# A two-layer transformer kernel on eight cores: narrow score units first in layer 1's linear attention, other banks for turned keys and gathers, marks turned inside group 3

## Chip, cores and metric

One Trainium2 chip, eight cores. Each core runs the same program on one of eight sequences (512 tokens of 128 values) and shares nothing with the others. The metric is the device time in microseconds of the slowest core. TensorE's two clock levels are 1.2 and 2.4 GHz; the profile gives the granted clock as a share of the higher.

## What is computed

Layer 0 (softmax attention with 16 heads, and a gated mixing layer) is not touched by the change. Layer 1 normalizes the result and adds a linear attention and a mixture of experts:

```python
phi_q = feature_map(q, gamma, beta)          # all products of pairs of the 16 normed values of a head
phi_k = feature_map(k, gamma, beta)
kv_cum = cumsum(phi_k[..., :, None] * v[..., None, :], axis=2)
num = einsum('bhtf,bhtfd->bhtd', phi_q, kv_cum)
den = einsum('bhtf,bhtf->bht', phi_q, cumsum(phi_k, axis=2))[..., None] + EPS
y = (num / den) @ Wo.T

scores_t = swapaxes(softmax(einsum('bsd,ed->bse', x, router_w)), 1, 2)
gate_vals, sel_idx = top_k(scores_t, 129)    # per expert, over the 512 tokens
h = gelu(tokens @ w1 + b1)
out[sel_idx] += (h @ w2 + b2) * gate_vals
```

Since the products of pairs are those of a squared dot product, the kernel works the attention out as (q . k)^2 for every pair of tokens, masked to the causal half.

## The kernel before

Everything is written out by hand: each engine has its list of instructions in program order, and semaphores join them. PS is the PSUM tensor with eight banks of 512 columns.

The 16 heads of layer 1 are worked in four groups of four (GROUPS, HPG). The 512 tokens are four key tiles of 128, and for causality key tile t is multiplied with the queries from 128 t on only: 512, 384, 256 and 128 columns. For each group:

- `norm(g)` (VectorE) scales the projections in banks 0 to 3 into PN; `turn_features(u)` (TensorE) turns them, keys for even u and queries for odd u, into the bank that `feature_bank(u)` names (6 and 7 for the first two, else 5); `features(u)` (ScalarE) copies them out to KF and QF.
- `scores(k)` (TensorE) makes one unit of scores, k = 4 g + i. `unit(k)` says which: i = 0 is tile 0 and i = 2 is tile 1, each with all four heads in banks 0 to 3; i = 1 and i = 3 are tiles 2 and 3 of two heads in banks 6 and 7. The latter are called narrow here, as they have 768 columns where tile 0 has 2048 and tile 1 has 1536.
- `square(k)` (ScalarE) squares a unit into A0 or A1, and frees its banks: `scores(k)` waits for the squares up to unit k - 2.
- GpSimd multiplies the diagonal block of each tile by the causal mask (`masked`), in a loop over the groups and tiles.
- `outputs(g, t)` (TensorE) multiplies tile t of A by the values and sums up in bank 4; `copy_outputs(g)` (ScalarE) copies the sum to ND; `turn_outputs(g)` and `divide(g)` follow. The outputs of group g - 1 stand between the scores of group g.

FIRST_WINDOW and SECOND_WINDOW name the features turned in the first and second half of a group.

The choice of tokens runs beside it. TensorE turns the gates' split (SPLIT) into bank 4; VectorE copies half of it to LEFT and sorts it (`sort_halves`, 17 rounds), finds the limit and writes OVER; ScalarE copies the scores to SCT (`sct_copied`). TensorE turns OVER (`turn_marks`) and counts the marks (`count_marks`) in bank 5; VectorE makes the one-hot tiles G (`one_hot`) of three lots of experts; TensorE gathers the tokens with them (`gather`, banks LOT_BANKS), and the experts follow (`hidden`, `expert_out`).

`keep_busy` issues matmuls whose result nobody reads: WARM_SCORES (2) of them stand ahead of the first scores and WARM_GROUP (6) at the end of group 0.

Of the kernel before, what the change touches and what calls it, by code (L numbers as in the profile page):

```python
# [22 lines left out]
TILES = S // P  # L23
# [17 lines left out]
WARM_ROUTER = 4  # L41
WARM_SCORES = 2
WARM_GROUP = 6
RING = 3
# [808 lines left out]
def layer1(nc, whole, PS, ident, causal, CONST, X1, XS, XH2, XL2, WVO1, WVRH, WVRL, WQKH, WQKL, WARM,  # L853
# [4 lines left out]
    PER_GROUP = 4  # L858
    FIRST_WINDOW = (2,), (5,), (7,), ()
    SECOND_WINDOW = (), (6,), (), ()  # L860
    UNITS1 = GROUPS * PER_GROUP
    WIDE = CAPACITY + CAPACITY % 2
    LOTS = (0, 3), (3, 6), (6, 8)
    LOT_BANKS = 2, 3, 7
    LOT_OF = {e: q for q, (a, b) in enumerate(LOTS) for e in range(a, b)}
# [7 lines left out]
    with ExitStack() as st:  # L873
# [94 lines left out]
        def unit(k):  # L968

            g, i = divmod(k, PER_GROUP)  # L970
            return (g, SPANS[2], slice(i - 1, i + 1), 6) if i % 2 else (g, SPANS[i // 2], slice(0, HPG), 0)

        def feature_bank(u):
            return 6 + u if u < 2 else 5

# [21 lines left out]
        def tensor(pe):  # L997
            def turn_features(u):

                if u == 0:  # L1000
                    pe.wait_ge(cleared, 4)
                if u % 2 == 0:
                    pe.wait_ge(pj_normed, u // 2 + 1)
                if u == 2:
                    pe.wait_ge(v_copied, TILES)
                elif u > 2:
                    pe.wait_ge(feats_out, u)
                for t in range(TILES):
                    last = nc.tensor.transpose(PS[:, feature_bank(u), cols(t)],  # L1009
                                               PN[:, t, u, :, :].rearrange("p h f -> p (h f)"), ident[:])  # L1010
                last.then_inc(feats_turned, 1)

            def scores(k):

                g, tiles, heads, bank = unit(k)
                if k == 0:
                    pe.wait_ge(pj_normed, GROUPS)
                if k % PER_GROUP == 0:
                    pe.wait_ge(feats_out, 2 * g + 2)
                if k >= 2:  # L1020
                    pe.wait_ge(sq_done, k - 1)
                a = 0
                for t in tiles:
                    for i, h in enumerate(range(HPG)[heads]):
                        rows = slice(SLOT * h, SLOT * (h + 1))
                        last = nc.tensor.matmul(PS[:, bank + i, a:a + S - P * t], KF[rows, g, cols(t)], QF[rows, g, P * t:S],  # L1026
                                                start=True, stop=True)
                    a += S - P * t
                last.then_inc(sc1_ready, 1)

            def outputs(g, t):

                if t == 0:
                    if g == 0:
                        pe.wait_ge(v_copied, TILES)
                        pe.wait_ge(sct_copied, 1)
                    else:
                        pe.wait_ge(nd_copied, g)
                pe.wait_ge(masked, TILES * g + t + 1)
                for i in range(HPG):  # L1040
                    last = nc.tensor.matmul(PS[SLOT * i:SLOT * (i + 1), 4, P * t:S], V1[:, t, HPG * g + i, :],  # L1041
                                            A[g % 2][:, i, at[t]:at[t + 1]], start=(t == 0),
                                            stop=(t == TILES - 1), skip_group_check=True)
                if t == TILES - 1:
                    last.then_inc(nd_ready, 1)

            def turn_outputs(g):
                pe.wait_ge(nd_copied, g + 1)
                if g == 0:
                    pe.wait_ge(places_copied, 1)  # L1050
                elif g == 1:
                    pe.wait_ge(sq_done, UNITS1)
                else:
                    pe.wait_ge(divided, g - 1)
                for t in range(TILES):
                    last = nc.tensor.transpose(PS[:, 5 + g % 2, cols(t)], ND[:, g % 3, cols(t)], ident[:])
                last.then_inc(nd_turned, 1)
# [32 lines left out]
            def gather(q):  # L1090

                a, b = LOTS[q]
                if q == 0:
                    pe.wait_ge(xs_split, 1)
                pe.wait_ge(sq_done, UNITS1 - 1 if q < 2 else UNITS1)
                pe.wait_ge(g_ready, q + 1)
# [7 lines left out]
            def hidden(e):  # L1104

                if e == 0:
                    pe.wait_ge(w_in, 32 * E)
                pe.wait_ge(xt_copied, max(LOT_OF[e] + 1, min(e, 1) * 2))
                if e >= 2:
# [79 lines left out]
            last.then_inc(sc_turned, 1)  # L1189
            pe.wait_ge(feats_out, 1)  # L1190
            keep_busy(nc, PS, WQKH[:, 0, :], WQKH[:].rearrange("p f n -> p (f n)"), WARM_SCORES, 6)
            for g in range(GROUPS):
                k = PER_GROUP * g
                scores(k)
                if g == 1:
                    turn_features(4)
                if g == GROUPS - 1:
                    count_marks()
                scores(k + 1)
                if g:  # L1200
                    outputs(g - 1, 0)
                    outputs(g - 1, 1)
                for u in FIRST_WINDOW[g]:
                    turn_features(u)
                scores(k + 2)
                scores(k + 3)
                if g == 0:
                    turn_features(3)
                    pe.wait_ge(sct_copied, 1)
                    keep_busy(nc, PS, WQKH[:, 0, :], WQKH[:].rearrange("p f n -> p (f n)"), WARM_GROUP, 4)  # L1210
                if g:
                    outputs(g - 1, 2)
                    outputs(g - 1, 3)
                for u in SECOND_WINDOW[g]:
                    turn_features(u)
                if g == 2:
                    turn_marks()
            gather(0)
# [50 lines left out]
        def scalar(act):  # L1269
# [73 lines left out]
            for k in range(UNITS1):  # L1343
                g, i = divmod(k, PER_GROUP)
                square(k)
                if k == 2:
                    features(3)
                if k == 4:
                    features(4)
                if k == 0:  # L1350
                    act.wait_ge(left_copied, 1)
                    nc.scalar.activation(SCT[:], PS[0:E, 4, :], ACT.Copy).then_inc(sct_copied, 1)
                if i == 1:
                    for u in FIRST_WINDOW[g]:
                        features(u)
# [23 lines left out]
        def vector(dve):  # L1379
# [154 lines left out]
            last.then_inc(sc_ready, 1)  # L1534
            for g in range(2, GROUPS):
                norm(g)
            dve.wait_ge(sc_turned, 1)
            nc.vector.tensor_copy(LEFT[:], PS[0:SLOT + E, 4, 0:S // 2]).then_inc(left_copied, 1)
            dve.wait_ge(left_copied, 1)
            sort_halves()  # L1540
# [50 lines left out]
        def gpsimd(pool):  # L1591
# [20 lines left out]
            for g in range(GROUPS):  # L1612
                for t in range(TILES):
                    pool.wait_ge(sq_done, PER_GROUP * g + (1, 3, 4, 4)[t])
                    diagonal = A[g % 2][:, :, at[t]:at[t] + P]
                    nc.gpsimd.tensor_tensor(diagonal, diagonal, causal[:].unsqueeze(1).broadcast_to([P, HPG, P]),  # L1616
                                            ALU.mult).then_inc(masked, 1)
# [52 lines left out]
```

## Time and profile before

| | |
|---|---|
| Time, median of 2 runs | 195.49 us (195.47 to 195.52) |
| Time of the profiled execution | 195.21 us |
| Span of its slowest core (core 2) | 193.5 us |
| Spans of the eight cores | 192.5 to 193.5 us |
| TensorE (PE) busy | 184.9 us (96%) |
| VectorE (DVE) busy | 146.5 us (76%) |
| ScalarE (ACT) busy | 128.8 us (67%) |
| GpSimd (POOL) busy | 71.2 us (37%) |

Times in the trace run from the span's start on core 2. PE is a matmul, PEld a weight load beside it. In the timeline consecutive instructions of one line are merged: start, duration, engine, line, operation, output<-input, count, and in brackets the idle time in front and what ended it. An fp32 matmul is two records, so an x8 row is four matmuls of the program. Matmuls overlap, so a record is a little longer than the time for which it keeps the engine from the next.

### The profile page before, as it was taken

What the parts mean: (1) busy time and instruction counts of PE and PEld (TensorE: products, weight loads), DVE (VectorE), ACT (ScalarE), POOL (GpSimd) and SP (SyncE); (2) the same over time, 40 slices, a digit from 0 to 9 for tenths busy, and PEclk for the clock granted to TensorE, in tenths of its full rate; (3) what the DMA queues carried; (4) which work ended last, traced back from release to release, by engine and by line L of the source; (5) the groups of instructions that cost most, each with busy time, mean ns of one, the idle gap of its engine ahead of it and who ended that gap; (6) DMA issues with size and microseconds to landing.
All of it is one profiled execution on the core that took longest, in us unless ns stands there. A gap on an engine that the chain in (4) does not pass through costs nothing.

```text
span 193.5 us, 4323 instructions; the slowest of 8 cores (192.5 to 193.5 us)
## 1 busy us (share of the span) xinstructions
PE 184.9 (96%) x1635; PEld 122.8 (63%) x1635; DVE 146.5 (76%) x321; ACT 128.8 (67%) x287; POOL 71.2 (37%) x80
## 2 busy tenths in 40 slices
PE   6899999999999999999999999997999999999994
PEld 6766663565564755646558466855555666898983
DVE  2677785798897988978787677999999384568653
ACT  3378877488577785775847555879889962574650
POOL 6089990020000000000600820249957854399200
PEclk9999999999999999999999999999999999999998
DMA  3780001503204050150500900000670000745001
GB/s 96 200 318 5 0 0 33 136 2 76 91 23 144 1 144 22 34 133 3 154 12 28 219 30 2 0 5 3 176 261 0 3 0 3 217 92 126 6 3 54
DMA packets 8101, 13.81 MB, mean 71 GB/s; under 512 B 1536, under 2 KB 2304, under 8 KB 8080
## 3 DMA queue, kind: packets, MB, share of 16 engines
q1 hardware_dynamic: 8080, 13.53, 24.9%
q8 instruction: 13, 0.21, 0.4%
q14 instruction: 8, 0.07, 0.1%
HBM read 13.20 MB, written 0.32 MB: 70 GB/s over the span
## 4 chain that ended last, share of the span: by engine, by line
PE 77%; DVE 9%; ACT 6%; DMA 3%; issue 2%; SPq 0%; ACTq 0%; DVEq 0%
PE PS L427 13%; PE PS L385 10%; PE PS L399 9%; PE PS L1026 6%; PE PS L1041 5%; PE PS L1124 4%; PE PS L1112 4%; DMA WRAW<-w_qkv 3%; DVE NMAX L706 3%; PE PS L447 3%; ACT PR L606 2%; PE PS L1099 2%; PE PS L1009 2%; PE PS L1143 2%; PE PS L565 2%
## 5 line engine op out<-in xcount | busy, mean ns | idle before, releaser
L606 ACT ACTIVATE PR<-PS,NMAX 128x512 f32<-128x512 f32 x64 | 43.4, 684 | 23.0 <-DVE NMAX L706 22.9
L706 DVE TENSOR_REDUCE NMAX<-PS 128x2 f32<-128x1024 f32 x32 | 39.0, 1221 | 1.2
L385 PE MATMUL PS<-QK 64*128 64x512 f32 x192 | 30.1, 418 | 0.1
L717 DVE COPY PT<-PS 128x512 f32<-128x512 f32 x32 | 22.0, 687 | 9.8 <-PE PS L399 9.8
L399 PEld LDWEIGHTS PS<-ident,PR 64*128 64x128 f32 x512 | 18.6, 139 | 17.0 <-issue 14.7
L427 PE MATMUL PS<-PT,V 128*64 128x512 f32 x112 | 27.3, 605 | 0.7 <-DVE PT L717 0.4
L399 PE MATMUL PS<-ident,PR 64*128 64x64 f32 x512 | 22.8, 228 | 0.6 <-ACT PT L614 0.6
L1616 POOL TENSOR_TENSOR A<-A,causal 128x512 f32<-128x512 f32 x16 | 20.0, 1281 | 6.4 <-ACT A L1282 6.4
L1282 ACT ACTIVATE A<-PS 128x768 f32<-128x768 f32 (+2 forms) x16 | 19.2, 1235 | 4.3 <-PE PS L1026 4.1
L614 ACT ACTIVATE PT<-PS 128x512 f32<-128x512 f32 x32 | 19.2, 599 | 2.7 <-PE PS L399 2.6
L340 POOL TENSOR_TENSOR KEY<-KEY 128x512 f32<-128x512 f32 x1 | 1.0, 1042 | 51.1 <-DVE KEY L804 51.1
L385 PEld LDWEIGHTS PS<-QK 64*128 64x128 f32 x192 | 16.1, 188 | 2.2 <-issue 0.9
L427 PEld LDWEIGHTS PS<-PT,V 128*64 128x64 f32 x112 | 6.8, 136 | 13.7 <-issue 12.2
L1026 PE MATMUL PS<-QF,KF 32*128 32x512 f32 (+3 forms) x128 | 14.3, 458 | 1.0 <-ACT A L1282 1.0
L1298 ACT ACTIVATE HG<-PS,CONST 128x129 f32<-128x129 f32 x32 | 9.1, 369 | 8.7 <-PE PS L1112 8.6
L1622 POOL TENSOR_SCALAR ONE<-POS,SLOT 128x512 fp32r<-128x512 f32 x6 | 12.5, 2098 | 6.1 <-DMA POS<-place_scratch 6.1
L71 DVE TENSOR_TENSOR QK<-PS,QK 128x512 fp32r<-128x512 f32 x16 | 10.9, 687 | 5.0 <-ACT QK L596 4.9
L606 ACT ACTIVATION_READ_ACCUMULATOR PR<-PS,NMAX 128x1 f32 x64 | 12.7, 199 | 0.0
L1026 PEld LDWEIGHTS PS<-QF,KF 32*128 32x128 f32 x128 | 8.4, 184 | 6.0 <-ACT A L1282 2.2
L596 ACT ACTIVATE QK<-PS 128x512 fp32r<-128x512 f32 x16 | 9.5, 596 | 3.2 <-PE PS L67 2.9
L1041 PE MATMUL PS<-A,V 128*32 128x512 f32 (+3 forms) x128 | 10.5, 439 | 0.0
L1124 PE MATMUL PS<-HG,W2F 128*128 128x129 f32 x64 | 8.5, 275 | 0.0
(278 smaller groups left out, 344.5 us busy)
## 6 DMA issues: line engine op xcount, KB each, us to landing
W1F<-w SPq DMA_DIRECT2D x8, 256.0 KB, 4.1
W2F<-w SPq DMA_DIRECT2D x8, 256.0 KB, 4.4
GT<-gate_scratch SPq DMA_DIRECT2D x8, 256.0 KB, 6.0
POS<-place_scratch SPq DMA_DIRECT2D x8, 256.0 KB, 3.8
RT<-inverse_scratch SPq DMA_DIRECT2D x14, 128.0 KB, 3.5
WRAW<-w_qkv SPq DMA_DIRECT2D x2, 384.0 KB, 8.4
WRAW<-w_qkv SPq DMA_DIRECT2D x1, 512.0 KB, 7.9
WO<-w_o SPq DMA_DIRECT2D x1, 512.0 KB, 8.7
```

The lines of the kernel that those rows point to most:

```text
L385: last = nc.tensor.matmul(PS[:, 2 * (c % 2) + s, :], QK[half, r, 0, qp, cols(i)], QK[half, r, 1, kp, :], start=(qp == 1), stop=(kp == 1))
L399: last = nc.tensor.transpose(PS[:, 4 + r, a:a + DH], PR[rows, c % 2, s, cols(t)], ident[rows, rows])
L427: last = nc.tensor.matmul(PS[HALVES[s], 6, :], V[:, t, h * DH:(h + 1) * DH], PT[n % 2][:, s, t, :], start=(t == 0), stop=(t == TILES - 1), ...
L606: last = nc.scalar.activation(PR[:, c % 2, s, :], PS[:, 2 * (c % 2) + s, :], ACT.Exp, bias=NMAX[:, c % 2, s:s + 1], accum_out=RSUM[:, c // ...
L614: nc.scalar.activation(turned_half(n, i, 1), PS[:, 5, :].rearrange("p (k q) -> p k q", q=DH), ACT.Copy).then_inc(tb_copied, 1)
L706: nc.vector.tensor_reduce(NMAX[:, c % 2, :], PS[:, b:b + 2, :], AX.X, ALU.max, negate=True).then_inc(max_ready, 1)
L717: nc.vector.tensor_copy(turned_half(n, i, 0), PS[:, 4, :].rearrange("p (k q) -> p k q", q=DH)).then_inc(ta_copied, 1)
L1026: last = nc.tensor.matmul(PS[:, bank + i, a:a + S - P * t], KF[rows, g, cols(t)], QF[rows, g, P * t:S], start=True, stop=True)
L1041: last = nc.tensor.matmul(PS[SLOT * i:SLOT * (i + 1), 4, P * t:S], V1[:, t, HPG * g + i, :], A[g % 2][:, i, at[t]:at[t + 1]], start=(t == ...
L1124: last = nc.tensor.matmul(PS[:, 4, 0:CAPACITY], W2F[:, e, cols(j)], HG[:, e % 2, j, 0:CAPACITY], start=(j == 0), stop=(j == HT - 1))
L1282: nc.scalar.activation(A[g % 2][:, heads, a:b], PS[:, bank:bank + heads.stop - heads.start, 0:b - a], ACT.Square, scale=FEAT ** -0.5).then ...
L1616: nc.gpsimd.tensor_tensor(diagonal, diagonal, causal[:].unsqueeze(1).broadcast_to([P, HPG, P]), ALU.mult).then_inc(masked, 1)
```

## The change

Within a group the units change places: i = 0 and 2 are now the narrow ones (banks 6 and 7), i = 1 is tile 0 and i = 3 is tile 1 (banks 0 to 3). The outputs and masks follow it with TILE_ORDER: tiles 0, 2, 3, 1. In group 0 the first three units stand ahead of all turns, features 2 and 3 are turned after them, feature 3 in bank 4, feature 4 at the end of group 0. All eight filler matmuls go. On VectorE the copy to LEFT stands between norm(2) and norm(3), and the wait for all norms stands at unit 1. The marks are turned in group 3 behind its first unit and counted behind its second. The first two gathers go to banks 6 and 7 in place of 2 and 3, with the waits that go with it.

```diff
-WARM_SCORES = 2
-WARM_GROUP = 6
-    FIRST_WINDOW = (2,), (5,), (7,), ()
+    FIRST_WINDOW = (), (5,), (7,), ()
+    TILE_ORDER = 0, 2, 3, 1
-    LOT_BANKS = 2, 3, 7
+    LOT_BANKS = 6, 7, 7
...
             g, i = divmod(k, PER_GROUP)
-            return (g, SPANS[2], slice(i - 1, i + 1), 6) if i % 2 else (g, SPANS[i // 2], slice(0, HPG), 0)
+            return (g, SPANS[i // 2], slice(0, HPG), 0) if i % 2 else (g, SPANS[2], slice(i, i + 2), 6)
 
         def feature_bank(u):
-            return 6 + u if u < 2 else 5
+            return 6 + u if u < 2 else 4 if u == 3 else 5
...
-                elif u > 2:
-                    pe.wait_ge(feats_out, u)
+                elif u == 3:
+                    pe.wait_ge(sct_copied, 1)
+                elif u > 3:
+                    pe.wait_ge(feats_out, u - 1 if u == 4 else u)
...
-                if k == 0:
+                if k == 1:
                     pe.wait_ge(pj_normed, GROUPS)
...
-            def outputs(g, t):
-
-                if t == 0:
+            def outputs(g, j):
+
+                t = TILE_ORDER[j]
+                if j == 0:
                     if g == 0:
                         pe.wait_ge(v_copied, TILES)
-                        pe.wait_ge(sct_copied, 1)
+                        pe.wait_ge(feats_out, 4)
                     else:
                         pe.wait_ge(nd_copied, g)
-                pe.wait_ge(masked, TILES * g + t + 1)
+                pe.wait_ge(masked, TILES * g + j + 1)
...
             last.then_inc(sc_turned, 1)
-            pe.wait_ge(feats_out, 1)
-            keep_busy(nc, PS, WQKH[:, 0, :], WQKH[:].rearrange("p f n -> p (f n)"), WARM_SCORES, 6)
             for g in range(GROUPS):
                 k = PER_GROUP * g
                 scores(k)
-                if g == 1:
-                    turn_features(4)
                 if g == GROUPS - 1:
-                    count_marks()
+                    turn_marks()
                 scores(k + 1)
+                if g == GROUPS - 1:
+                    count_marks()
                 if g:
                     outputs(g - 1, 0)
                     outputs(g - 1, 1)
                 for u in FIRST_WINDOW[g]:
                     turn_features(u)
                 scores(k + 2)
+                if g == 0:
+                    turn_features(2)
+                    turn_features(3)
                 scores(k + 3)
                 if g == 0:
-                    turn_features(3)
-                    pe.wait_ge(sct_copied, 1)
-                    keep_busy(nc, PS, WQKH[:, 0, :], WQKH[:].rearrange("p f n -> p (f n)"), WARM_GROUP, 4)
+                    turn_features(4)
...
-                if g == 2:
-                    turn_marks()
...
                 square(k)
-                if k == 2:
-                    features(3)
-                if k == 4:
-                    features(4)
                 if k == 0:
                     act.wait_ge(left_copied, 1)
                     nc.scalar.activation(SCT[:], PS[0:E, 4, :], ACT.Copy).then_inc(sct_copied, 1)
+                if k in (1, 2, 4):
+                    features((2, 3, 4)[k // 2])
...
-            for g in range(2, GROUPS):
-                norm(g)
+            norm(2)
             dve.wait_ge(sc_turned, 1)
             nc.vector.tensor_copy(LEFT[:], PS[0:SLOT + E, 4, 0:S // 2]).then_inc(left_copied, 1)
+            norm(3)
...
-                for t in range(TILES):
-                    pool.wait_ge(sq_done, PER_GROUP * g + (1, 3, 4, 4)[t])
+                for t in TILE_ORDER:
+                    pool.wait_ge(sq_done, PER_GROUP * g + (2, 4, 3, 3)[t])
```

TensorE from the turned gates (SPLIT) to the first units of group 1. QF and KF are features, so their rows are scores: 512 columns is tile 0, 384 tile 1, 256 with 128 a narrow unit; PN rows are turned features, WQKH rows fillers. Before:

```order
L1188 MATMUL PS<-ident,SPLIT 8x128 x2
L77 MATMUL PS<-WQKH 128x512 x2
L1026 MATMUL PS<-QF,KF 128x512 x4
L1026 MATMUL PS<-QF,KF 128x256 x2
L1026 MATMUL PS<-QF,KF 128x128 x2
L1009 MATMUL PS<-ident,PN 128x128 x4
L1026 MATMUL PS<-QF,KF 128x384 x4
L1026 MATMUL PS<-QF,KF 128x256 x2
L1026 MATMUL PS<-QF,KF 128x128 x2
L1009 MATMUL PS<-ident,PN 128x128 x4
L77 MATMUL PS<-WQKH 128x512 x6
L1026 MATMUL PS<-QF,KF 128x512 x4
```

And now:

```order
L1194 MATMUL PS<-ident,SPLIT 8x128 x2
L1027 MATMUL PS<-QF,KF 128x256 x2
L1027 MATMUL PS<-QF,KF 128x128 x2
L1027 MATMUL PS<-QF,KF 128x512 x4
L1027 MATMUL PS<-QF,KF 128x256 x2
L1027 MATMUL PS<-QF,KF 128x128 x2
L1010 MATMUL PS<-ident,PN 128x128 x8
L1027 MATMUL PS<-QF,KF 128x384 x4
L1010 MATMUL PS<-ident,PN 128x128 x4
L1027 MATMUL PS<-QF,KF 128x256 x2
L1027 MATMUL PS<-QF,KF 128x128 x2
L1027 MATMUL PS<-QF,KF 128x512 x4
```

Both fillers are gone, a third unit stands ahead of the turns, and a turn more stands ahead of group 1.

TensorE from the end of group 2 into group 3; OVER rows turn the marks, SELR rows count them, A rows are outputs. Before:

```order
L1041 MATMUL PS<-A,V 32x128 x4
L1064 MATMUL PS<-ident,OVER 128x8 x4
L1026 MATMUL PS<-QF,KF 128x512 x4
L1074 MATMUL PS<-SELR,CR 128x8 x4
L1077 MATMUL PS<-SELR,CR 128x48
L1077 MATMUL PS<-SELR,CR 128x32
L1077 MATMUL PS<-SELR,CR 128x16
L1079 MATMUL PS<-SELR,CR 128x64
L1026 MATMUL PS<-QF,KF 128x256 x2
L1026 MATMUL PS<-QF,KF 128x128 x2
```

And now:

```order
L1043 MATMUL PS<-A,V 32x384 x4
L1027 MATMUL PS<-QF,KF 128x256 x2
L1027 MATMUL PS<-QF,KF 128x128 x2
L1066 MATMUL PS<-ident,OVER 128x8 x4
L1027 MATMUL PS<-QF,KF 128x512 x4
L1076 MATMUL PS<-SELR,CR 128x8 x4
L1079 MATMUL PS<-SELR,CR 128x48
L1079 MATMUL PS<-SELR,CR 128x32
L1079 MATMUL PS<-SELR,CR 128x16
L1081 MATMUL PS<-SELR,CR 128x64
```

A narrow unit stands ahead of the marks now, and tile 0 still stands between their turning and their counting.

VectorE from the reciprocal of the gates' sums to the sort (PN rows are norms, the MAX row is the sort's first). Before:

```order
L1530 RECIPROCAL LX<-LX 128x4
L1532 TENSOR_TENSOR SPLIT<-LG,LX 128x2x8 x2
L1446 TENSOR_TENSOR PN<-PS,VAR 128x4x8x16 x2
L1538 COPY LEFT<-PS 40x256
L1385 MAX TOPS<-LEFT 40x8
```

And now:

```order
L1531 RECIPROCAL LX<-LX 128x4
L1533 TENSOR_TENSOR SPLIT<-LG,LX 128x2x8 x2
L1447 TENSOR_TENSOR PN<-PS,VAR 128x4x8x16
L1538 COPY LEFT<-PS 40x256
L1447 TENSOR_TENSOR PN<-PS,VAR 128x4x8x16
L1386 MAX TOPS<-LEFT 40x8
```

The last norm has moved behind the copy, between it and the sort.

## Rows read from the trace of the kernel before

**Rows 1.** The page: busy time over the span, and TensorE's granted clock in 40 slices
```profile
PE 184.9 (96%) x1635; PEld 122.8 (63%) x1635; DVE 146.5 (76%) x321; ACT 128.8 (67%) x287; POOL 71.2 (37%) x80
...
PEclk9999999999999999999999999999999999999998
```

**Rows 2.** TensorE's waits, 118 us to the end: us in total, times, longest
```profile
PE PS L1026 <- ACT A L1282: 1.0, 2, 0.8
```

**Rows 3.** Timeline, TensorE, group 0: start, duration, what, xcount [idle before <-releaser]
```profile
128.80 0.38 PE L1188 MATMUL PS<-ident,SPLIT 128*8 128x128 f32 x2
128.94 0.70 PE L77 MATMUL PS<-WQKH 128*128 128x512 f32 x2
129.61 1.78 PE L1026 MATMUL PS<-QF,KF 32*128 32x512 f32 x16
...
135.17 1.63 PE L77 MATMUL PS<-WQKH 128*128 128x512 f32 x6
136.73 1.14 PE L1026 MATMUL PS<-QF,KF 32*128 32x512 f32 x8
```

**Rows 4.** Timeline, ScalarE, group 0 and the first output copy
```profile
130.82 1.88 ACT L1282 ACTIVATE A<-PS 128x2048 f32<-128x2048 f32 x1 [1.43 <-PE PS L1026]
132.60 0.56 ACT L1352 ACTIVATE SCT<-PS 8x512 f32<-8x512 f32 x1
133.07 0.78 ACT L1282 ACTIVATE A<-PS 128x768 f32<-128x768 f32 x1
133.76 0.76 ACT L1273 ACTIVATE KF<-PS,CONST 128x512 f32<-128x512 f32 x1
134.42 1.42 ACT L1282 ACTIVATE A<-PS 128x1536 f32<-128x1536 f32 x1
...
144.50 0.60 ACT L1289 ACTIVATE ND<-PS 128x512 f32<-128x512 f32 x1
```

**Rows 5.** Timeline, VectorE: norms, copy to sort, end of the choice, one-hot tiles
```profile
128.28 1.28 DVE L1446 TENSOR_TENSOR PN<-PS,VAR 128x512 f32<-128x512 f32 x2
129.47 0.41 DVE L1538 COPY LEFT<-PS 40x256 f32<-40x256 f32 x1
...
149.57 0.47 DVE L1409 TENSOR_SCALAR OVER<-SCT,LIMIT 8x512 f32<-8x512 f32 x1
...
154.49 4.62 DVE L1465 TENSOR_TENSOR G<-IOTA,PS 128x1560 fp32r<-128x1560 f32 x3
```

**Rows 6.** Timeline, TensorE, groups 1 and 2
```profile
137.80 0.66 PE L1009 MATMUL PS<-ident,PN 128*128 128x128 f32 x4
138.39 0.92 PE L1026 MATMUL PS<-QF,KF 32*128 32x256 f32 x8
139.24 1.71 PE L1041 MATMUL PS<-A,V 128*32 128x512 f32 x16
...
144.35 1.78 PE L1026 MATMUL PS<-QF,KF 32*128 32x512 f32 x16
```

**Rows 7.** Timeline, TensorE, group 3: marks turned, and the first gather
```profile
150.59 0.41 PE L1064 MATMUL PS<-ident,OVER 8*128 8x8 f32 x4
...
158.00 0.41 PE L1099 MATMUL PS<-G,XSL 128*128 128x390 f32 x1 [0.18 <-issue]
```

**Rows 8.** Timeline, GpSimd: the masks of group 0 and the first of group 1
```profile
135.35 6.23 POOL L1616 TENSOR_TENSOR A<-A,causal 128x512 f32<-128x512 f32 x5
```

**Rows 9.** Timeline, TensorE: the opening fillers
```profile
1.60 4.89 PE L77 MATMUL PS<-ident 128*128 128x128 f32 x28 [1.60 <-POOL ident L287]
```

**Rows 10.** TensorE's opening fillers by shape, 3.5 to 4.5 us: xcount | busy, mean ns
```profile
L77 PE MATMUL PS<-ident 128*128 128x128 f32 x6 | 1.5, 421 | 0.0
```

**Rows 11.** The same fillers, 5.5 to 6.6 us
```profile
L77 PE MATMUL PS<-ident 128*128 128x128 f32 x9 | 1.2, 275 | 0.0
```

**Rows 12.** Stretches at the end: length; busy PE, PEld, DVE, ACT, POOL; granted clock, DMA share, GB/s
```profile
191.00:192.00 1.00, 0.00 (x0) 0.00 (x0) 0.23 (x1) 0.00 (x0) 0.00 (x0) 1.00 0.26 90
192.00:193.00 1.00, 0.00 (x0) 0.00 (x0) 0.00 (x0) 0.00 (x0) 0.00 (x0) 0.75 0.51 172
```

More of the change, by code:

```diff
@@ L1029, in scores @@
                 last.then_inc(sc1_ready, 1)
-            def outputs(g, t):
-                if t == 0:
+            def outputs(g, j):
+                t = TILE_ORDER[j]
+                if j == 0:
                     if g == 0:
                         pe.wait_ge(v_copied, TILES)
-                        pe.wait_ge(sct_copied, 1)
+                        pe.wait_ge(feats_out, 4)
                     else:
                         pe.wait_ge(nd_copied, g)
-                pe.wait_ge(masked, TILES * g + t + 1)
+                pe.wait_ge(masked, TILES * g + j + 1)
                 for i in range(HPG):
                     last = nc.tensor.matmul(PS[SLOT * i:SLOT * (i + 1), 4, P * t:S], V1[:, t, HPG * g + i, :],
-                                            A[g % 2][:, i, at[t]:at[t + 1]], start=(t == 0),
-                                            stop=(t == TILES - 1), skip_group_check=True)
-                if t == TILES - 1:
+                                            A[g % 2][:, i, at[t]:at[t + 1]], start=(j == 0),
+                                            stop=(j == TILES - 1), skip_group_check=True)
+                if j == TILES - 1:
                     last.then_inc(nd_ready, 1)
@@ L1051, in turn_outputs @@
                 elif g == 1:
-                    pe.wait_ge(sq_done, UNITS1)
+                    pe.wait_ge(xt_copied, 1)
                 else:
@@ L1094, in gather @@
                     pe.wait_ge(xs_split, 1)
-                pe.wait_ge(sq_done, UNITS1 - 1 if q < 2 else UNITS1)
+                if q < 2:
+                    pe.wait_ge(sq_done, UNITS1 - 1)
+                else:
+                    pe.wait_ge(xt_copied, 2)
                 pe.wait_ge(g_ready, q + 1)
@@ L1107, in hidden @@
                     pe.wait_ge(w_in, 32 * E)
+                    pe.wait_ge(sq_done, UNITS1)
                 pe.wait_ge(xt_copied, max(LOT_OF[e] + 1, min(e, 1) * 2))
@@ L1194, in tensor @@
                 scores(k)
-                if g == 1:
-                    turn_features(4)
+                if g == GROUPS - 1:
+                    turn_marks()
+                scores(k + 1)
                 if g == GROUPS - 1:
                     count_marks()
-                scores(k + 1)
                 if g:
```

## Prediction, made before the changed kernel was run

> **What bounds the kernel now.** I read the page first: TensorE is busy for 184.9 us of the 193.5 and its granted clock is at 9 or more tenths, the higher level of 2.4 GHz, in all slices but the last [rows 1]. Such a kernel gets shorter only where TensorE stands idle, does work that isn't needed, or runs at the lower clock. The list of TensorE's waits from layer 1 on gives the idle time: 1.0 us in two pieces, both before scores and both for ScalarE's squares of group 0 [rows 2]. TensorE's timeline shows the work that isn't needed: two fillers ahead of the scores and six at the end of group 0 [rows 3]. From 136.73 to the first gather at 158.00 the only gap is 0.18 us of issue [rows 3, 7]. So the edit can win at most the 1.0 us of idle time and what the fillers hold up, the six being 1.56 us from start to next start (136.73 - 135.17) and the two 0.43 (129.61 - 129.18, where the work ahead of them ends). Then I read the three engines that feed TensorE here: ScalarE (squares, features), VectorE (the choice of tokens) and GpSimd (masks) [rows 4, 5, 8].
>
> **Durations that I use.** A record overlaps the next one by some 0.09 us, so there are two figures: how long the engine is held, and when the result can be used. TensorE: the unit of tile 0 holds it 1.07 us before a transpose (137.80 - 136.73), 0.86 before another unit (1.78 in one record with a narrow unit, less 0.92), and its square can start 1.17 after it does (between its 1.14 and the 1.21 from 129.61 to the square at 130.82); a narrow unit holds it 0.85 (139.24 - 138.39), result after 0.92, and I take the same for the unit of tile 1, which has as many columns per head; four transposes 0.59 (138.39 - 137.80) [rows 3, 4, 6]. ScalarE: square of tile 0 held 1.78, result 1.88; narrow square 0.69 and 0.78; features 0.66 and 0.76; square of tile 1 1.33 and 1.42; copy of the scores 0.47 and 0.56 [rows 4]. I add 0.04 us for a hand-over, the gaps of this size between a result and the work that it releases.
>
> **Group 0, replayed in the new order.** The transposes of the split gates end at 129.18 (128.80 + 0.38) [rows 3].
> - Narrow unit 0 starts at 129.18 instead of 129.61: it needs neither the two fillers nor the norms, since its banks 6 and 7 are not the norms' banks. ScalarE squares it from 130.12 and copies the scores from 130.82.
> - Unit 1 (tile 0) needs norm(3). VectorE now copies LEFT first, from 129.20 to 129.61 (0.41), and norm(3) takes 0.64 (half of the 1.28 for two) to 130.25 [rows 5]. TensorE waits 0.4 us. Unit 1 runs from 130.25, and its square from 131.42 to 133.30.
> - From there ScalarE is solid: features(2) 133.20 to 133.86, square 2 to 134.55, features(3) to 135.21 (usable 135.32), square 3 to 136.54 (usable 136.64), square 4, features(4) to 137.9.
> - TensorE under it: narrow unit 2 ends at 132.0 and the turns of 2 and 3 at 133.1; unit 3 waits for square 1 until 133.35 (0.3 us); turn 4 ends at 134.8; unit 4 of group 1 waits for features(3) until 135.36 (0.6); unit 5 waits for square 3 until 136.68 (0.7).
>
> Nothing in this is filler, but the four waits add up to 2.0 us, twice the idle time of before. Unit 5 starts at 136.68 where unit 4 started at 136.73 in the profile of before: what is won up to here is work done ahead, four transposes (0.59) and one narrow unit (0.85), plus 0.05, together 1.49 us.
>
> **Groups 1 and 2.** The same instructions in another order; I look for a new wait. The masks of group 0 start when GpSimd is free, at 135.35, and take 1.25 each (6.23 for five) [rows 8]: ready at 136.6, 137.85, 139.1, 140.35. Outputs of tile 0 and tile 2 start at 137.75, those of tiles 3 and 1 at 141.3: covered, the nearest one (the second mask) by some 0.7 us. Square 5 runs from 137.9 and is usable at 139.8, unit 7 wants it at 140.4: covered by 0.6. In group 2 the like is square 9, usable at 146.55, wanted by unit 11 at 147.3: covered by 0.7. ScalarE's work in a group is 4.49 for squares, 1.32 for two features and 0.50 for a copy of outputs, 6.3 us, against TensorE's 6.24 in group 2 (150.59 - 144.35) [rows 4, 6, 7]. The two are level, so a slip on ScalarE would show.
>
> The Trainium skill says in TensorEngine Tiling (Array Packing), PSUM Bottleneck, that packing small matmuls speeds TensorE up but not the emptying of PSUM, which may become the limit. The trace agrees in group 0, where both waits of before are for squares [rows 2].
>
> **Group 3.** Before, from unit 4 to the turning of the marks TensorE needed 150.59 - 136.73 = 13.86 us. From unit 5 on it is 13.86 less 0.59 (turn 4) less 0.85 (unit 4) plus 0.85 (unit 12, now ahead of the marks), 13.27, so TensorE is there at 136.68 + 13.27 = 149.95 [rows 3, 6, 7]. The marks need OVER, which ended at 149.57 + 0.47 = 150.04 before [rows 5]. The sort in front of it is one chain on VectorE, which now starts behind norm(3), at 130.25 instead of 129.88 (129.47 + 0.41): 0.37 late. OVER is there at 150.41, and TensorE waits 0.46 us in the middle of group 3. That is the term that cuts the gain: VectorE's chain, not TensorE, sets the time here.
>
> Behind it TensorE had 158.00 - 150.59 = 7.41 us up to the gather; without one narrow unit, already done, 6.56 [rows 6, 7]. The one-hot tiles: the first was ready 1.54 (a third of 4.62) behind 154.49, at 156.03, so 5.44 us after the marks began to turn; it follows the same steps now, and 5.44 is less than 6.56, so it is in time by 1.1 us. The banks 6 and 7 for the gathers cost nothing, as square 14 is over about 1 us before. The gather starts at 150.43 + 6.56 = 156.99 instead of 158.00: **1.01 us earlier**.
>
> **Behind the gather** TensorE is without a wait for another engine until its last us in [rows 2]; the copies, the placing DMA and the gates hang on the gathers or on TensorE's transposes and move with them, and the gates' own DMAs start earlier, with the copy of the scores (131.4 against 133.16). I take the 1.01 us through to the end whole. The profiled execution took 195.21 us (span 193.5) and the median of the runs is 195.49; 195.49 - 1.01 is **194.5 us**.
>
> **The rivals.**
> - *The marks are no bound.* If the sort isn't late, or TensorE arrives behind OVER, the gather starts at 149.95 + 6.56 = 156.51: 1.49 us gained, **194.0 us**. Against it: the choice is one uninterrupted chain of fixed length, and OVER would have to be 0.46 us earlier than its rows say. Chance 0.08.
> - *A slip on ScalarE or of the masks.* ScalarE has 6.3 us of work against 6.24, and its chain in group 0 has no slack. A slip of up to 0.46 us in front of the marks costs nothing, being inside TensorE's wait; a slip of 1 us leaves 0.5 us of gain, **195.0 us**. Chance 0.14.
> - *The clock falls: slower than before.* The six fillers run where TensorE would wait. Now it waits 2.0 us in four pieces between 129.8 and 136.7 with no filler. The price is in the kernel's first us: TensorE began at 1.6 us, and the same filler matmul took 421 ns between 3.5 and 4.5 us and 275 ns from 5.5 us on [rows 9 to 11]; the slow stretch was 2.9 to 3.9 us long, so at half rate 1.5 to 1.9 us of work is late, say 1.7. In front of the marks 0.46 of it is hidden: 194.5 + 1.2 = 195.7. Behind them all of it counts: 196.2. So **195.7 to 196.2 us**, slower than before by up to 0.7, and it decides as soon as more than 1.5 us is lost ahead of the marks. Against it: the longest new wait is 0.7 us, and before one of 0.8 [rows 2] passed with the granted clock at its higher level [rows 1]; at the end of the kernel the clock was still 1.00 in the us from 191, with TensorE idle, and fell in the one from 192 [rows 12]. For it: eight cores, and the slowest counts. Chance 0.20.
> - That the change does nothing is part of the second: waits that take up all 1.49 us.
>
> The Trainium skill, Perfetto Trace Analysis, Matmul Optimizations, says that TensorE scales its power with its use, so matmuls should be back to back; by that rule taking fillers away is the wrong way, and the result is the third rival's. The trace of before holds its clock through a similar wait, which is why I leave it at 0.20.
>
> **How the numbers follow.** Forecast as worked out: 0.58. The likeliest is 194.5. Below it lies the 194.0 of the first rival, above it 195.0 and 195.7 to 196.2. The range 193.9 to 196.1 takes in all four but for the worst of the clock. A measurement of this kernel can tell about 2% from no change, which is 3.9 us. Faster by that would need more than all idle time and fillers, 1.0 + 1.56 + 0.43 = 3.0 us: 0.01. Slower by it needs the clock to fall more than twice: 0.02. Within 2%: 0.97.
>
> **What would show it.** Right: in group 0 waits of about 0.4, 0.3, 0.6 and 0.7 us, for a norm, square 1, features(3) and square 3; one wait of about 0.5 us for OVER in group 3; no wait for a mask or a one-hot tile; the gather about 1.0 us earlier after allowing for where layer 1 starts; granted clock 1.00. Wrong: TensorE arriving behind OVER, a sort that starts at its old time, a granted clock under 1.00 between 129 and 158, or a wait for masks in group 1.

## The result, and the profile after

| | before | changed |
|---|---|---|
| Time, median | 195.31 us (10 runs) | 193.96 us (11 runs) |
| Ratio to before | | 0.9927, 95% interval 0.9909 to 0.9946 |
| Profiled execution | 195.21 us | 193.50 us |
| Span of its slowest core | 193.5 us | 191.8 us (core 6) |

The kernel is 1.4 us faster (195.49 x 0.0073; the interval is 1.1 to 1.8), where 1.0 us was forecast, and its time lies at the lower end of the range, not in its middle. In some executions of the kernels told of below some of the cores had a lower granted clock for nearly the whole kernel, whatever the kernel; these timings are left out, so some kernels have no ratio and are read by distances in the trace, on the other cores. Of the page, the busy time and the clock, which answer to [rows 1]:

```profile
PE 183.5 (96%) x1627; PEld 121.6 (63%) x1627; DVE 146.1 (76%) x321; ACT 129.2 (67%) x287; POOL 72.2 (38%) x80
...
PEclk9999999999999999999999999999999999999999
```

TensorE's granted clock is at its higher level in every slice. Its waits from layer 1 on, as in [rows 2] (us in total, times, longest):

```profile
PE PS L1027 <- ACT A L1285: 0.7, 2, 0.4
PE PS L1027 <- ACT QF L1276: 0.5, 1, 0.5
PE PS L1010 <- DVE PN L1447: 0.4, 1, 0.4
PE PS L1027 <- DVE PN L1447: 0.3, 1, 0.3
```

The wait for PN at L1010 is the one ahead of the first turned features, which both kernels have (0.4 us in each). The others are the four that were forecast: a norm, two squares, features(3). They add up to 1.5 us of idle record time (2.0 forecast). No wait of a matmul for a mask, for OVER or for the gather stands in the list. The wait for OVER stands with TensorE's weight loads, ahead of the marks:

```profile
PEld PS L1066 <- DVE OVER L1410: 0.2, 1, 0.2
```

TensorE's timeline on core 6, which answers to [rows 3, 7]:

```profile
128.63 0.38 PE L1194 MATMUL PS<-ident,SPLIT 128*8 128x128 f32 x2
128.94 0.92 PE L1027 MATMUL PS<-QF,KF 32*128 32x256 f32 x8
130.12 1.79 PE L1027 MATMUL PS<-QF,KF 32*128 32x512 f32 x16 [0.26 <-DVE PN L1447]
...
133.26 0.93 PE L1027 MATMUL PS<-QF,KF 32*128 32x384 f32 x8 [0.32 <-ACT A L1285]
...
135.30 0.92 PE L1027 MATMUL PS<-QF,KF 32*128 32x256 f32 x8 [0.53 <-ACT QF L1276]
136.64 1.14 PE L1027 MATMUL PS<-QF,KF 32*128 32x512 f32 x8 [0.42 <-ACT A L1285]
...
149.04 0.92 PE L1027 MATMUL PS<-QF,KF 32*128 32x256 f32 x8
150.00 0.34 PE L1066 MATMUL PS<-ident,OVER 8*128 8x8 f32 x3
...
156.24 0.44 PE L1104 MATMUL PS<-G,XSL 128*128 128x390 f32 x1
```

Each core starts layer 1 at its own time, so I count from the start of the last transposes of the gates (128.80 on core 2 before, 128.63 on core 6 now). Counted so, all eight cores agree within 0.02 us:

| from the gates' last transposes, us | before | forecast | changed |
|---|---|---|---|
| start of unit 5 | (unit 4: 7.93) | 7.88 | 8.01 |
| marks begin to turn | 21.79 | 21.63 | 21.37 |
| first gather | 29.20 | 28.19 | 27.61 |
| from the gather to the last matmul's end | 32.76 | 32.76 | 32.79 |

The gain at the gather is 1.6 us instead of 1.0, and nothing of it is given back behind.

VectorE and GpSimd, which answer to [rows 5, 8]:

```profile
129.05 0.42 DVE L1538 COPY LEFT<-PS 40x256 f32<-40x256 f32 x1 [0.26 <-PE PS L1194]
129.39 0.67 DVE L1447 TENSOR_TENSOR PN<-PS,VAR 128x512 f32<-128x512 f32 x1
129.99 0.41 DVE L1386 MAX8 TOPS<-LEFT 40x8 f32<-40x256 f32 x1
...
148.01 0.28 DVE L1405 TENSOR_TENSOR BOTH<-TOPS,TURNED 8x128 f32<-8x128 f32 x1
...
148.76 1.19 DVE L1410 TENSOR_SCALAR OVER<-SCT,LIMIT 8x512 f32<-8x512 f32 x1
```

```profile
146.63 1.27 POOL L1617 TENSOR_TENSOR A<-A,causal 128x512 f32<-128x512 f32 x1 [1.30 <-ACT A L1285]
148.40 3.92 POOL L1617 TENSOR_TENSOR A<-A,causal 128x512 f32<-128x512 f32 x3 [0.50 <-ACT A L1285]
```

OVER took 1.19 us (0.47 before), and BOTH, a few steps ahead of it, 0.28. BOTH fell between two masks, of which one ended at 147.90 (146.63 + 1.27) and the next began at 148.40; OVER fell beside that next one. Before, on core 2, BOTH was the long one, and the masks on GpSimd ended (148.96) just ahead of its end (149.11):

```profile
147.96 1.15 DVE L1404 TENSOR_TENSOR BOTH<-TOPS,TURNED 8x128 f32<-8x128 f32 x1
```

```profile
143.99 4.97 POOL L1616 TENSOR_TENSOR A<-A,causal 128x512 f32<-128x512 f32 x4 [2.41 <-ACT A L1282]
```

### The profile page after: what moved, and what is told of

The parts are those of the page before. It is cut to its first block, busy times and chain, and to the rows that moved or that the text cites. A ratio compares the mean times of both kernels' runs of the same rounds, so it can differ in the third digit from the quotient of the medians.

```text
span 191.8 us, 4306 instructions; the slowest of 8 cores (190.9 to 191.8 us)
## 1 busy us (share of the span) xinstructions
PE 183.5 (96%) x1627; PEld 121.6 (63%) x1627; DVE 146.1 (76%) x321; ACT 129.2 (67%) x287; POOL 72.2 (38%) x80
## 4 chain that ended last, share of the span: by engine, by line
PE 81%; DVE 8%; ACT 7%; issue 2%; POOL 0%; ACTq 0%; POOLq 0%; DVEq 0%
PE PS L425 13%; PE PS L383 10%; PE PS L397 9%; PE PS L1027 5%; PE PS L1043 5%; PE PS L75 4%; PE PS L1130 4%; PE PS L1118 4%; DVE NMAX L704 3%; PE PS L445 3%; ACT PR L604 2%; PE PS L1104 2%; ACT A L1285 2%; PE PS L1149 2%; PE PS L563 2%; PE PS L63 2%
## 5 line engine op out<-in xcount | busy, mean ns | idle before, releaser
L1623 POOL TENSOR_SCALAR ONE<-POS,SLOT 128x512 fp32r<-128x512 f32 x6 | 13.1, 2203 | 7.3 <-DMA POS<-place_scratch 7.3
L1027 PE MATMUL PS<-QF,KF 32*128 32x256 f32 (+3 forms) x128 | 14.3, 459 | 1.5 <-ACT A L1285 0.7
L1027 PEld LDWEIGHTS PS<-QF,KF 32*128 32x128 f32 x128 | 7.8, 184 | 4.9 <-ACT A L1285 2.1
L75 PE MATMUL PS<-ident 128*128 128x128 f32 x38 | 7.2, 371 | 1.6 <-POOL ident L285 1.6
```

Source lines behind the costliest of these rows:

```text
L75: nc.tensor.matmul(PS[:, bank, 0:x.shape[1]], w, x, start=True, stop=True)
```

## The experiments

All runs are measured by the same two distances, from the last transposes of the gates to the marks and to the first gather. Values are those of the cores whose clock stayed at the higher level; others are named. The new order of the units by itself was not run, and the differences between these rows are not parts of one sum.

| kernel | marks | gather | ratio to before |
|---|---|---|---|
| before | 21.79 | 29.20 | |
| changed | 21.37 | 27.60 | 0.9927 (0.9909 to 0.9946) |
| norm(3) first | 21.08 | 27.31 | 0.9915 (0.9884 to 0.9947) |
| mask held | 21.16 | 27.34 | |
| both | 20.87 | 27.05 | 0.9906 (0.9880 to 0.9931) |
| marks at the old place | 21.36 | 28.47 | 1.0104 (1.0056 to 1.0152) |
| gathers in banks 2, 3 | 21.37 | 28.33 | |
| tile 3 last | 21.37 | 27.60 | |
| feature 3 in bank 5 | 21.74 | 27.98 | |
| before, no fillers around group 0 | 21.70 | 29.11 | 1.0104 (1.0063 to 1.0145) |
| changed, no fillers at all in layer 1 | | (clock low on all) | 1.0040 (1.0016 to 1.0064) |

### The mask held until OVER is written

```diff
                 for t in TILE_ORDER:
                     pool.wait_ge(sq_done, PER_GROUP * g + (2, 4, 3, 3)[t])
+                    if g == 2 and t == TILE_ORDER[1]:
+                        pool.wait_ge(taken, 1)
```

> The changed kernel in which GpSimd's second mask of group 2 waits until OVER is written. In the changed kernel OVER takes 1.19 us (0.47 before), and the combining step BOTH 0.28 (1.15 before); each long one lies beside a mask on GpSimd and ends with it. Theory: VectorE's operation is held up by the mask; with no mask beside them both are short, OVER 0.47 us, and it ends 0.7 us earlier. TensorE is then the bound and arrives 0.1 us or less earlier: 27.5 to 27.6 us. Rival: the length of OVER comes from its operands or its place and stays 1.19 us. Second rival: the later masks make the outputs of group 2 wait, and the gather comes later than 27.6 us.

VectorE, GpSimd and TensorE of this run, core 6:

```profile
150.03 0.47 DVE L1410 TENSOR_SCALAR OVER<-SCT,LIMIT 8x512 f32<-8x512 f32 x1
```

```profile
150.65 5.04 POOL L1619 TENSOR_TENSOR A<-A,causal 128x512 f32<-128x512 f32 x4 [1.48 <-DVE OVER L1410]
```

```profile
129.90 0.38 PE L1194 MATMUL PS<-ident,SPLIT 128*8 128x128 f32 x2
...
150.30 0.92 PE L1027 MATMUL PS<-QF,KF 32*128 32x256 f32 x8
151.06 0.29 PE L1066 MATMUL PS<-ident,OVER 8*128 8x8 f32 x3
...
157.24 0.44 PE L1104 MATMUL PS<-G,XSL 128*128 128x390 f32 x1
```

OVER took 0.47 us with no mask beside it, and the masks started behind it. The marks came after 21.16 us and the gather after 27.34, so the hold-up cost the changed kernel 0.21 us at the marks and 0.26 at the gather, not the 0.1 at most that I had expected. I had read the wait for OVER off the matmuls' records, where it doesn't show: the narrow unit in front of the marks kept TensorE for 0.96 us in the changed kernel (150.00 - 149.04) and for 0.76 here (151.06 - 150.30), and the weight loads' wait for OVER of 0.2 us is gone. So the changed kernel is still bound by OVER, and VectorE's step is held up by the mask beside it. The Trainium skill states this in SBUF — State Buffer, Who interferes with whom: VectorE and GpSimd share one pair of ports; an instruction of VectorE with two SBUF inputs contends for it with one of GpSimd that reads SBUF, and so can a tensor_scalar in a two-port mode, where whichever was issued first has the pair for its whole length. The traces agree for the two steps named: BOTH (two inputs) 1.15 us beside a mask and 0.28 without, OVER (tensor_scalar) 1.19 and 0.47. For OVER this run changed nothing but the mask; BOTH is known from the two kernels only, and whether the tensor_scalar runs in that mode no run shows. The steps of the sort kept their 0.40 to 0.42 us beside masks.

### norm(3) in front of the copy to LEFT

```diff
             norm(2)
+            norm(3)
             dve.wait_ge(sc_turned, 1)
             nc.vector.tensor_copy(LEFT[:], PS[0:SLOT + E, 4, 0:S // 2]).then_inc(left_copied, 1)
-            norm(3)
```

> The changed kernel with norm(3) put back in front of the copy to LEFT. I measure every run by the time from the start of the last transposes of the split gates to the first gather on TensorE: 29.20 us before, 27.61 after. Theory: the copy to LEFT in front of norm(3) costs 0.26 us, in which VectorE waits for the turned gates; put back, norm(3) is done when unit 0 is, ScalarE's chain through group 0 starts about 0.24 us earlier, the sort 0.26 us, and the gather with them: 27.35 to 27.4 us, TensorE without a wait for a norm. Rival: the early copy is what lets the scores be copied and feature 3 be turned in time; then ScalarE or TensorE waits for it and the gather comes at 27.6 us or later.

TensorE, core 3:

```profile
128.92 0.38 PE L1194 MATMUL PS<-ident,SPLIT 128*8 128x128 f32 x2
129.24 2.75 PE L1027 MATMUL PS<-QF,KF 32*128 32x256 f32 x24
...
150.02 0.35 PE L1066 MATMUL PS<-ident,OVER 8*128 8x8 f32 x3
...
156.25 0.45 PE L1104 MATMUL PS<-G,XSL 128*128 128x390 f32 x1
```

Three units run in one piece with no wait for a norm, and the marks and the gather come 0.29 us earlier (21.08 and 27.31; core 3, shown, has 0.02 more; forecast 27.35 to 27.4). This part of the change is a loss: VectorE stood idle for 0.26 us for the turned gates, where a norm could have run.

### Both

> The changed kernel with both edits of the first runs: norm(3) in front of the copy to LEFT, and GpSimd's second mask of group 2 held until OVER is written. Measured on TensorE from the last transposes of the gates to the first gather: 27.60 us in the changed kernel, 27.31 with the norm first, 27.34 with the mask held. Theory: with the norm first the marks come 21.08 us after the gates' transposes, still behind the held-up OVER; without it TensorE is there at 21.16 - 0.24 = 20.9, and 6.2 us later comes the gather: 27.1 us. Rival: the norm-first run already takes the whole 0.3 us that either gives, and 27.3 comes out.

VectorE and TensorE, core 2:

```profile
149.30 0.47 DVE L1410 TENSOR_SCALAR OVER<-SCT,LIMIT 8x512 f32<-8x512 f32 x1
```

```profile
129.40 0.38 PE L1194 MATMUL PS<-ident,SPLIT 128*8 128x128 f32 x2
...
150.27 0.29 PE L1066 MATMUL PS<-ident,OVER 8*128 8x8 f32 x3
...
156.45 0.45 PE L1104 MATMUL PS<-G,XSL 128*128 128x390 f32 x1
```

The gather comes after 27.05 us on all eight cores, 0.55 less than in the changed kernel; marks to gather is 6.18. The profiled executions took 193.74 us here and 193.50 in the changed kernel, as the slowest core of each started layer 1 at 129.40 and 128.63. I ran it beside the changed kernel again:

> The kernel with the norm first and the mask held, once more, beside the changed kernel. Theory: 27.05 us to the gather on every core, 0.55 us less than the changed kernel, so a ratio to before lower by 0.003: 0.989 to 0.991. Rival: the 0.55 us is given back behind the gather, and the two ratios are equal.

> The changed kernel itself, timed beside the next one on the same chip. All theories: 27.60 us from the gates' transposes to the first gather on every core, ratio to before 0.992 to 0.994.

The changed kernel gave 27.60 us and 27.61 again on all cores, the other 27.05 or 27.06 on the four cores whose clock was at the higher level throughout. The times were 193.66 and 193.99 us for the changed kernel and 192.84 and 193.66 for the other, whose ratio to before is 0.9878 (0.9817 to 0.9939). The 0.55 us are shown at the gather. In the time of the slowest core they lie inside the intervals, so that the version is faster than the changed kernel is likely and not shown.

### The marks at the old place

```diff
                 scores(k)
                 if g == GROUPS - 1:
-                    turn_marks()
+                    count_marks()
                 scores(k + 1)
-                if g == GROUPS - 1:
-                    count_marks()
...
+                if g == 2:
+                    turn_marks()
```

> The changed kernel with the marks turned at the end of group 2 and counted behind the first unit of group 3, as before. Theory: TensorE is at the marks about 0.95 us before OVER and waits, so the narrow unit that stood ahead comes behind: 27.61 + 0.85 = 28.45 us. Rival: OVER is no bound and the place of the marks is free: 27.6 us.

> The changed kernel with the marks at the end of group 2 once more, as four cores of the first run lost their clock there. Theory: 28.47 us on cores whose granted clock stays 1.00, and about 1.6 us more on those where it falls behind the wait of 0.89 us for OVER; some cores fall again. Rival: that fall belonged to the disturbed run, and all cores show 28.47 us.

Clock by core in the second run, and TensorE on core 7:

```profile
core 0: 192.3 us, clock 0.998
...
core 4: 195.6 us, clock 0.982
core 5: 193.5 us, clock 0.988
```

```profile
149.85 0.35 PE L1066 MATMUL PS<-ident,OVER 8*128 8x8 f32 x3 [0.89 <-DVE OVER L1410]
...
152.64 2.09 PE L1027 MATMUL PS<-QF,KF 32*128 32x512 f32 x8
...
160.15 0.45 PE L1104 MATMUL PS<-G,XSL 128*128 128x390 f32 x1
```

On cores 0, 3 and 6 the gather came after 28.47 us, 0.87 later than in the changed kernel, as expected: the wait for OVER, 0.89 us, is in the open. All eight cores had this wait; on the other five the granted clock fell to its lower level behind it, at a different moment on each. On core 7, shown, the unit of tile 0 took 2.09 us instead of 1.14. The gather came 1.6 us later on cores 1, 2 and 5 (30.06 to 30.10) and 3.2 later on cores 4 and 7 (31.67). The first run had shown 28.47 us on two cores and 30.04 to 30.10 on four. So the place of the marks is worth 0.87 us where the clock holds, and much more to the slowest core: the whole kernel is slower than before. What decides which core falls is not shown.

### The fillers

The kernel before without its eight fillers around group 0:

```diff
-WARM_SCORES = 2
-WARM_GROUP = 6
+WARM_SCORES = 0
+WARM_GROUP = 0
```

> The kernel before with the two and six fillers around group 0 left out and nothing else changed. Theory: the fillers mostly stand where TensorE would wait for ScalarE (features(3) is done at 136.5 on core 2 and unit 4 started at 136.73), and the marks wait for OVER at 150.04 soon after, so 29.20 us becomes 28.95 to 29.0: most of the gain is not the fillers. Rival (the clock): the granted clock falls between the scores' start and group 2 and the time grows to 30 us or more. Second rival: the six fillers hold TensorE for their whole 1.56 us, and 27.6 us comes out.

Clock, wait and stretches of core 7 (length; busy PE, PEld, DVE, ACT, POOL; granted clock, DMA share, GB/s):

```profile
core 7: 195.8 us, clock 0.991
```

```profile
137.47 1.84 PE L1026 MATMUL PS<-QF,KF 32*128 32x512 f32 x8 [1.20 <-ACT QF L1273]
```

```profile
136.00:138.00 2.00, 0.81 (x7) 0.38 (x9) 1.83 (x7) 2.00 (x3) 2.00 (x3) 0.94 0.02 9
138.00:140.00 2.00, 2.00 (x12) 0.71 (x4) 1.86 (x8) 0.70 (x2) 2.00 (x3) 0.50 0.26 74
```

Seven cores gained 0.09 us (29.11; I had said 0.2 to 0.25). The wait for features(3) was 1.19 to 1.20 us on all eight; on core 7 the clock fell to its lower level behind it, and its gather came after 30.70. In the three other executions behind the ratio one core, three cores and one core have a mean clock of 0.979 to 0.990 (core 7 here 0.991). So the second rival fell, as the fillers cost almost nothing in the old order (0.09 us, not 1.56), and the first holds on the cores that lost the clock: leaving the fillers out there makes the kernel slower (1.0104). In the changed kernel, whose four waits are 0.53 us at most, no core lost the clock here in either profiled execution, and in the executions behind its ratio no core's mean clock is below 0.996. What its fillers would cost in the new order was not run.

The changed kernel without the fillers that it keeps (the longest wait, for the norm, becomes 2.1 us), with stretches of core 5:

```diff
-WARM_FEATURES = 7
-WARM_ROUTER = 4
+WARM_FEATURES = 0
+WARM_ROUTER = 0
```

> The changed kernel without the seven fillers ahead of the first turned features and the four ahead of the gates' transposes, which the change keeps. Theory (the clock): leaving out a filler costs nothing in the waits themselves, since TensorE waits for VectorE there, but with idle stretches of over 1 us two times in 4 us the granted clock falls on some or all cores ahead of the scores and each of them loses about 1.6 us: 29 us and more from the gates to the gather where it falls, 27.60 where it doesn't. Rival: fillers do nothing, 27.6 us or less on all cores at granted clock 1.00.

```profile
124.00:126.00 2.00, 0.01 (x1) 0.00 (x0) 1.97 (x5) 1.87 (x4) 0.00 (x0) 1.00 0.00 0
126.00:128.00 2.00, 1.25 (x10) 1.01 (x11) 1.86 (x9) 2.00 (x6) 0.14 (x1) 0.83 0.00 0
128.00:130.00 2.00, 2.00 (x14) 1.31 (x13) 1.41 (x4) 0.71 (x3) 2.00 (x3) 0.50 0.04 12
```

The clock fell on all eight cores. The gather came after 28.91 to 29.07 us on four of them and 27.85 to 28.03 on the others, where it rose again earlier: 1.3 to 1.5 us late and 0.3 to 0.4. Part of the low stretch lies under waits for ScalarE and VectorE. So my 1.6 us is not the price of every fall: it was less here, and twice that on two cores with the marks at the old place.

### Feature 3 in bank 5

```diff
-            return 6 + u if u < 2 else 4 if u == 3 else 5
+            return 6 + u if u < 2 else 5
...
-                elif u == 3:
-                    pe.wait_ge(sct_copied, 1)
-                elif u > 3:
-                    pe.wait_ge(feats_out, u - 1 if u == 4 else u)
+                elif u > 2:
+                    pe.wait_ge(feats_out, u)
```

> The changed kernel with feature 3 turned in bank 5 again, behind the copy of feature 2, as before. Theory: TensorE has to wait for features(2) ahead of the turn, some 1.5 us in one piece, features(3) comes 0.1 us and the square of unit 3 0.34 us later, and the gather at 27.95 us; with so long a wait the clock can fall on some cores, and then it is 29.5 us there. Rival: the bank is free of charge, 27.6 us.

```profile
134.00:136.00 2.00, 1.25 (x8) 0.92 (x12) 1.86 (x7) 1.76 (x4) 1.92 (x6) 0.77 0.30 92
136.00:138.00 2.00, 2.00 (x12) 0.76 (x8) 1.85 (x7) 1.16 (x2) 2.00 (x3) 0.50 0.77 228
```

Six cores show 27.98 us behind a wait of 1.43 us for features(2), as forecast within 0.03. On cores 6 and 7, with the same wait, the clock fell (the rows are core 6's) and the gather came after 28.83 and 28.88, not the 29.5 that I had said. The other bank is worth 0.38 us, and it shortens a wait that is long enough to lose the clock.

### The gap ahead of the gather

```diff
-    TILE_ORDER = 0, 2, 3, 1
+    TILE_ORDER = 0, 2, 1, 3
```

> The changed kernel with the outputs and masks in the order of tiles 0, 2, 1, 3 instead of 0, 2, 3, 1: as before the outputs ahead of the first gather are those of a tile with 128 columns. From the marks to the gather TensorE took 7.41 us before with a unit of 0.85 more in it, so 6.56, and 6.23 in the changed kernel. Theory: the last 0.3 us, with the 0.18 us of issue time ahead of the gather, come from the short matmuls at the end of the outputs, which the engine's own queue can't issue fast enough; with tile 3 last the gap of 0.18 is back and the gather comes at 27.8 us. Rival: the gap belongs to the gathers' banks and waits, and 27.6 us stays, without a gap.

```profile
156.92 0.44 PE L1104 MATMUL PS<-G,XSL 128*128 128x390 f32 x1
```

27.60 us and no gap: this theory fell. Then the banks alone:

```diff
-    LOT_BANKS = 6, 7, 7
+    LOT_BANKS = 2, 3, 7
...
-                    pe.wait_ge(sq_done, UNITS1 - 1)
+                    pe.wait_ge(sq_done, UNITS1)
```

> The changed kernel with the first two gathers in banks 2 and 3 again, which they may only use when the square of unit 15 (tile 1) has freed them. Theory: the gap of 0.18 us in front of the first gather of the kernel before was this wait, for the square of tile 1, and no issue time; here that square ends at 156.86 us on core 6 where the gather started at 156.24, so the gather comes 0.66 us later, 28.25 us after the gates' transposes, with a gap in front. Rival: the banks don't matter and 27.6 us stays.

ScalarE and TensorE, core 7:

```profile
155.05 2.16 ACT L1285 ACTIVATE A<-PS 128x768 f32<-128x768 f32 x2 [1.37 <-PE PS L1027]
```

```profile
157.31 0.41 PE L1104 MATMUL PS<-G,XSL 128*128 128x390 f32 x1 [0.65 <-issue]
```

The last square ends at 157.21 and the gather starts at 157.31, behind 0.65 us that the profile puts down to issue: 28.33 us, 0.73 later. Here the gap shows 0.08 us less than the wait costs, as the record in front of it overlaps the time for which TensorE is kept. The same stood before the change. There the first gather needed bank 2, which square 14 (tile 1) frees; the two last squares began at 156.44, and the first of them is over after its 1.42 us [rows 4], at 157.86, just ahead of the 158.00 of [rows 7]:

```profile
156.44 2.16 ACT L1282 ACTIVATE A<-PS 128x1536 f32<-128x1536 f32 x2 [1.71 <-PE PS L1026]
```

What this wait cost before can be read from the last outputs of a group, ahead of the marks (group 1) and ahead of the gather (group 2):

```profile
149.80 0.86 PE L1041 MATMUL PS<-A,V 128*32 128x256 f32 x16
...
156.96 0.86 PE L1041 MATMUL PS<-A,V 128*32 128x256 f32 x16
```

The same work kept TensorE for 0.79 us ahead of the marks (150.59 - 149.80) and for 1.04 ahead of the gather (158.00 - 156.96): the wait cost 0.25 us.

## Why the prediction was wrong

The direction and the four waits with what ends them were as predicted, the size was not: the term up to the marks was 0.26 us too large, the term behind them 0.33, and the gain so much too small.

- **Work done ahead in group 0: right.** TensorE was to arrive at the marks 21.15 us after the gates' transposes (149.95 - 128.80). With OVER out of the way it did at 21.16 (mask held). That the two agree so closely is luck: unit 5 started 0.13 us later than forecast (8.01, not 7.88), and from there to the marks TensorE needed 13.15 us, not 13.27, mostly as the narrow unit ahead of the marks kept it for 0.76 and not 0.85. The masks and squares of groups 1 and 2 were covered, as said.
- **When OVER is ready: mis-sized.** The step was "OVER is there at 150.41, and TensorE waits 0.46 us", 21.61 from the transposes; it was there at 21.32 (149.95 - 128.63), and the wait was 0.21. I took the choice for a chain of fixed length. It has two steps that take longer while a mask runs beside them. Moving the masks freed BOTH (0.87 us less) and caught OVER (0.72 us more); the sort began 0.1 us earlier than I had it. These make 0.25 of the 0.29. That the two nearly cancel is luck too: nothing in the change was meant to put BOTH between two masks and OVER beside one. The 1.15 us of BOTH and the mask's end beside it were in the trace of before, in rows that I did not read.
- **From the marks to the gather: mis-sized.** "7.41 without one narrow unit, 6.56" was 6.23. I had noted the 0.18 us ahead of the gather as issue and kept it; it was a wait for square 14, worth 0.25 us, which the new banks take away, as the gathers in banks 2 and 3 show by bringing such a wait back at 0.73. I had written that the banks cost nothing and not seen that they bring something. Of the other 0.08 us, 0.06 lies in the marks and the unit of tile 0 behind them, which keep TensorE for 1.30 us now (151.30 - 150.00) and kept it for 1.36 before (151.95 - 150.59); why was not tried.
- **The rivals.** The first (marks no bound, 1.49 us) came nearest in size to the 1.6 us, by luck: the marks still bind. ScalarE did not slip. The clock did not fall in the changed kernel; in the kernels with waits of 0.89 to 1.43 us it fell on some cores each time, and with one of 2.1 us on all. The rule of the Trainium skill that I had set beside this rival (Perfetto Trace Analysis, Matmul Optimizations: keep matmuls back to back) is borne out by those, not by the changed kernel, which left out eight fillers and kept its clock.
- **Behind the gather: right.** 32.79 us against 32.76.

## What to carry to other kernels

When an order of work is changed, look for instructions of VectorE that are longer than their likes, and at what GpSimd does beside them: their length moves with the order. A gap marked as issue in front of an instruction with several semaphores may be a wait for a buffer, so compare it with the end of that buffer's last reader. Fillers and short waits belong together: here the fillers could go in an order whose waits were 0.53 us at most, while taken away alone they cost the clock on one to three cores of eight, and the slowest is the one that counts.

## What the runs showed of the hardware that I had not expected

- Beside a mask on GpSimd a step of VectorE with two SBUF inputs took 1.15 us instead of 0.28, and a tensor_scalar 1.19 instead of 0.47; both ended within 0.3 us behind the mask's end.
- Behind a wait of TensorE of 0.89 us and the small matmuls of the marks the granted clock fell to half on five of eight cores of one execution; behind the 0.8 us of [rows 2] it fell on none. All eight cores had the same wait, and the loss was 1.6 us on three of them and 3.2 on two.
- TensorE's unit of tile 0 kept it 1.07 us ahead of a transpose and 0.86 ahead of another unit, the same matmuls both times [rows 3, 6].
